# Vision tower with a routed expert layer: another order of the rounds and of the end

### What is the reference?

```python
# x: 32 images, 49 patches each, width 192 (1568 tokens)
h = tok(x)                                    # patch embedding
h = h + retention(layernorm(h))               # L0 attention with a decay mask
h = h + gated_heads(layernorm(h))             # 12 heads of 64, routed by gates
h = h + latent_context_attention(layernorm(h))  # 12 heads of 16, rotary
n = layernorm(h)
probs = softmax(n @ Wr.T)                     # 16 experts
top_p, top_idx = top_k(probs, 2)
for e in range(16):                           # W1: 192 x 768, W2: 768 x 192
    y += gate[e] * (gelu(n @ W1[e] + b1[e]) @ W2[e] + b2[e])
h = h + n + y
```

### What does the change do?

It does four things. The lists of steps of the loop's round and of the last round get another order on TensorE, ScalarE, VectorE and GpSimd, with the same steps; the last round's unread products (`warm`) are placed otherwise. Ahead of the experts TensorE gets 14 unread products after the experts' numbers are known, and 8 more after the rows are scattered. The first expert tile's up-projection stands ahead of the wait for the second tile's rows. The results of the experts lie in memory by partition and chunk: both choices of all tiles of a chunk (5, 5, 4 and 2 tiles) are one run of bytes for each partition, so each chunk is read with one transfer in place of two.

```diff
-BACK = 4
+BACK = (0, 5, 10, 14, TILES)
...
-    token = np.arange(TILES) * P + r[:, None]
-    small[:, C_TOKEN:C_REGION] = np.stack([token, token + TOKENS], -1).reshape(P, 2 * TILES)
+    first_of_tile = np.array([2 * lo + t - lo for lo, hi in zip(BACK, BACK[1:]) for t in range(lo, hi)])
+    second_of_tile = np.array([lo + hi + t - lo for lo, hi in zip(BACK, BACK[1:]) for t in range(lo, hi)])
+    part = np.stack([first_of_tile, second_of_tile], -1).reshape(2 * TILES)
+    small[:, C_TOKEN:C_REGION] = part + 2 * TILES * r[:, None]
...
-            for c in range(BACK):
-                for k in range(2):
-                    r0 = k * TOKENS + c * TB * P
-                    sp.dma_start(back[k][:, c * TB:(c + 1) * TB, :],
-                                 parts[r0:r0 + TB * P, :].rearrange("(t p) d -> p t d", p=P)).then_inc(s_slot[c], 16)
+            parts_of = parts[0:2 * TOKENS, :].rearrange("(p r) d -> p r d", p=P)
+            for c, (lo, hi) in enumerate(PARTS):
+                sp.dma_start(back[:, 2 * lo:2 * hi, :], parts_of[:, 2 * lo:2 * hi, :]).then_inc(s_slot[c], 16)
...
+            def warm(n):
+
+                for _ in range(n):
+                    pe.matmul(PS[0][:, 0:128], ident[:, :], ident[:, :], start=True, stop=True, skip_group_check=True)
+
-            def four(i, last):
+            def four(i, last, first=False):
 
                 for b in (0, 2):
                     hidden(b, 4 * i + b + 1)
+                    if first and b == 0:
+                        turn(1, 16)
                     hidden(b + 1, 4 * i + b + 2)
...
+            pe.wait_ge(s_route, EXPERTS_KNOWN)
+            warm(14)
+            pe.wait_ge(s_scat, 16 * 2 * TILES + 16)
+            warm(8)
             turn(0, 16)
-            turn(1, 16)
-            with pe.Fori(0, QUAD - 1) as i:
+            four(0, False, first=True)
+            with pe.Fori(1, QUAD - 1) as i:
                 four(i, False)
...
-            for c in range(BACK):
-                y0, y1 = (back[k][:, c * TB:(c + 1) * TB, :] for k in range(2))
-                h = h_all[:, c * TB:(c + 1) * TB, :]
-                dve.wait_ge(s_slot[c], 32 * (E // SLOTS) + 32)
+            for c, (lo, hi) in enumerate(PARTS):
+                y0, y1 = back[:, 2 * lo:lo + hi, :], back[:, lo + hi:2 * hi, :]
+                h = h_all[:, lo:hi, :]
+                dve.wait_ge(s_slot[c], 32 * (E // SLOTS) + 16)
...
                 q(*b0)
                 if C:
                     turn_x(2, *c0)
+                q(*b1)
+                if C:
                     turn_x(2, *c1)
                     qkv1(*c0)
                     qkv1(*c1)
-                q(*b1)
+                k(*b0)
                 if C:
                     turn_qk1(*c0)
-                k(*b0)
+                k(*b1)
                 if C:
                     s1(*c0)
                     turn_qk1(*c1)
-                k(*b1)
+                v(*b0)
                 if C:
                     s1(*c1)
+                v(*b1)
+                if C:
                     turn_p1(*c0)
-                v(*b0)
...
-                turn_q(*b1)
-                turn_k(*b0)
+                turn_p(*b0)
                 if C:
                     turn_x(3, *c0)
-                turn_k(*b1)
-                s(*b0)
+                s(*b1)
                 if C:
                     turn_x(3, *c1)
+                pv(*b0)
+                if C:
+                    router(*c0)
+                    router(*c1)
                 turn_x(0, *a0)
-                s(*b1)
+                turn_x(0, *a1)
+                proj(*b0)
                 qk0(*a0)
-                if C:
-                    router(*c0)
-                turn_x(0, *a1)
-                if C:
-                    router(*c1)
-                s0(*a0)
                 qk0(*a1)
                 if C:
                     pe.wait_ge(S["rlg"], c0[1])
                 v0_(*a0)
-                turn_p(*b0)
+                s0(*a0)
+                turn_p(*b1)
                 s0(*a1)
                 if C:
                     pe.wait_ge(S["rlg"], c1[1])
                 v0_(*a1)
-                pv(*b0)
-                turn_p(*b1)
                 o0(*a0)
+                pv(*b1)
+                o0(*a1)
                 if C:
                     ranks(i - 1)
-                o0(*a1)
-                pv(*b1)
-                proj(*b0)
                 proj(*b1)
```

More of the change, by code:

```diff
@@ L246, in vit_tower @@
         token = sb("token", [ET, YE, 1], U32)
-        back = [ring_flat[0:P, TILES * D * k:TILES * D * (k + 1)].rearrange("p (t d) -> p t d", t=TILES) for k in range(2)]
+        back = ring_flat[0:P, 0:2 * TILES * D].rearrange("p (r d) -> p r d", r=2 * TILES)
+        PARTS = list(zip(BACK, BACK[1:]))
         h_all = sb("h_all", [P, TILES, D])
@@ L914, in round_ @@
                     turn_qk1(*c1)
-                k(*b1)
+                v(*b0)
                 if C:
                     s1(*c1)
-                    turn_p1(*c0)
-                v(*b0)
-                if C:
-                    turn_p1(*c1)
-                    pv1(*c0)
                 v(*b1)
                 if C:
-                    turn_om(*c0)
-                    pv1(*c1)
-                    out1(*c0)
+                    turn_p1(*c0)
+                    turn_p1(*c1)
                 turn_q(*b0)
                 if C:
+                    pv1(*c0)
+                turn_q(*b1)
+                turn_k(*b0)
+                if C:
+                    pv1(*c1)
+                turn_k(*b1)
+                if C:
+                    turn_om(*c0)
+                s(*b0)
+                if C:
                     turn_om(*c1)
+                    out1(*c0)
                     out1(*c1)
@@ L937, in round_ @@
                 tok(i + 1, 1)
-                turn_q(*b1)
-                turn_k(*b0)
+                turn_p(*b0)
                 if C:
                     turn_x(3, *c0)
-                turn_k(*b1)
-                s(*b0)
+                s(*b1)
                 if C:
                     turn_x(3, *c1)
-                turn_x(0, *a0)
-                s(*b1)
-                qk0(*a0)
+                pv(*b0)
                 if C:
                     router(*c0)
+                    router(*c1)
+                turn_x(0, *a0)
                 turn_x(0, *a1)
-                if C:
-                    router(*c1)
-                s0(*a0)
+                proj(*b0)
+                qk0(*a0)
                 qk0(*a1)
@@ L996, in last @@
                 turn_x(2, *c0)
+                pe.wait_ge(S["v0"], b1[1])
+                turn_x(2, *c1)
                 pe.wait_ge(S["h2"], c0[1] + 2)
                 q(*b0)
+                pe.wait_ge(S["xnT1"], b0[1])
+                qkv1(*c0)
+                pe.wait_ge(S["xnT1"], b1[1])
+                qkv1(*c1)
                 pe.wait_ge(S["h2"], c1[1] + 2)
                 q(*b1)
-                pe.wait_ge(S["v0"], b1[1])
-                turn_x(2, *c1)
                 pe.wait_ge(S["cq"], b0[1])
                 k(*b0)
[L1005 to L1010, removed]
                 pe.wait_ge(S["rope"], c0[1])
@@ L1013, in last @@
                 turn_qk1(*c0)
+                pe.wait_ge(S["cq"], b1[1])
+                k(*b1)
+                pe.wait_ge(S["q1T"], c0[1])
+                s1(*c0)
                 pe.wait_ge(S["ck"], b0[1])
                 v(*b0)
-                pe.wait_ge(S["q1T"], c0[1])
-                s1(*c0)
                 pe.wait_ge(S["ck"], b1[1])
@@ L1024, in last @@
                 turn_q(*b0)
+                pe.wait_ge(S["sub1"], c0[1])
+                turn_p1(*c0)
                 pe.wait_ge(S["v"], b1[1])
@@ L1030, in last @@
                 turn_k(*b0)
-                pe.wait_ge(S["sub1"], c0[1])
-                turn_p1(*c0)
+                pe.wait_ge(S["p1T"], c0[1])
+                pv1(*c0)
                 pe.wait_ge(S["qT"], b1[1])
@@ L1058, in last @@
                 turn_om(*c1)
+                turn_p(*b0)
+                pe.wait_ge(S["omT"], c1[1])
+                out1(*c1)
+                pe.wait_ge(S["sub"], b1[1])
+                turn_p(*b1)
                 pe.wait_ge(S["pT"], b0[1])
                 pv(*b0)
-                turn_p(*b1)
-                pe.wait_ge(S["omT"], c1[1])
-                out1(*c1)
                 pe.wait_ge(S["pT"], b1[1])
@@ L1094, in last @@
                 turn_qk1(*b0)
+                warm('01')
+                warm('11')
+                pe.wait_ge(S["q1T"], b0[1])
+                ranks(i - 1)
+                warm('11')
+                warm('10')
                 pe.wait_ge(S["rope"], b1[1])
@@ L1126, in last @@
                 turn_om(*b0)
-                warm('01')
+                warm('10')
                 pe.wait_ge(S["om"], 3 * b1[1])
@@ L1136, in last @@
                 warm('01')
+                warm('00')
                 warm('11')
+                warm('01')
                 warm('10')
                 warm('11')
```

(217 more changed lines are left out.)

102 lines of the change are left out of this document (31 added, 71 removed).

### What did one profiled run look like?

The page is one execution under the profiler, slowest core; times in us unless marked ns, Lnnn a source line. Parts: engine busy times, 40 slices in busy tenths (PEclk is TensorE's granted clock), DMA queues, the critical chain, the costliest instruction groups (busy, mean ns, idle before and its releaser), DMA issues.

```text
span 712.0 us, 19191 instructions
## 1 busy us (share of the span) xinstructions
PE 629.9 (88%) x6848; PEld 498.5 (70%) x6848; DVE 428.0 (60%) x1530; ACT 332.0 (47%) x653; POOL 297.2 (42%) x398
## 2 busy tenths in 40 slices
PE   7698999999999999999999897893599999999970
PEld 6557568578568568568568456672599999999970
DVE  3867588588588588588588495546244444444424
ACT  1054534435435345344345253222277777777740
POOL 2521641761762661671671562374133333333220
PEclk9999999999999999999999998997699999999995
DMA  8520010000000001001000389000355355421107
GB/s 308 150 76 19 2 23 16 17 17 17 17 4 30 17 0 34 17 0 34 17 0 0 88 234 319 10 11 27 100 179 173 115 178 177 141 81 42 36 23 203
DMA packets 28706, 52.53 MB, mean 74 GB/s; under 512 B 4427, under 2 KB 19631, under 8 KB 28290
## 3 DMA queue, kind: packets, MB, share of 16 engines
q1 hardware_dynamic: 21272, 40.00, 18.2%
q0 software_dynamic: 5408, 10.35, 4.6%
q10 hardware_dynamic: 1994, 1.76, 0.8%
HBM read 37.97 MB, written 14.13 MB: 73 GB/s over the span
## 4 chain that ended last, share of the span: by engine, by line
PE 66%; DVE 13%; issue 7%; POOL 6%; DMA 5%; SPq 1%; ACT 1%; POOLq 0%; DVEq 0%
PE slot L388 11%; PE slot L372 8%; PE slot L762 7%; PE slot L693 6%; PE slot L377 5%; PE slot L831 5%; PE slot L767 4%; PE slot L718 3%; PE slot L700 3%; PE slot L686 3%; PE slot L875 3%; POOL expert_rows L1466 3%; PE slot L823 2%; DMA b<-in_w_last 2%; PE slot L863 2%
## 5 line engine op out<-in xcount | busy, mean ns | idle before, releaser
L1388 POOL TENSOR_SCALAR mv<-mv 98x2 f32<-98x2 f32 x32 | 7.6, 236 | 204.3 <-DVE mv L1624 204.3
L465 POOL DMA_INDIRECT expert_parts<-ye,token x40 | 39.8, 996 | 121.1 <-DVE ye L553 114.1
L762 PE MATMUL slot<-ring,xnT 128*113 128x384 f32 x192 | 73.0, 502 | 3.5 <-DVE ring L1600 1.9
L533 DVE COPY pT<-ring 128x1152 f32 x40 | 32.3, 807 | 63.8 <-PE slot L377 60.5
L372 PE MATMUL slot<-xeT,pT 128*128 128x128 f32 x480 | 63.4, 283 | 0.0
L372 PEld LDWEIGHTS slot<-xeT,pT 128*128 128x128 f32 x480 | 58.9, 195 | 2.4
L1171 ACT ACTIVATE xnT<-slot 96x196 f32<-96x196 f32 (+1 forms) x64 | 19.1, 329 | 73.1 <-PE slot L686 37.0
L762 PEld LDWEIGHTS slot<-ring,xnT 128*113 128x113 f32 x192 | 31.0, 179 | 25.1 <-issue 5.7
L767 PE MATMUL slot<-ring,xnT 64*113 64x384 f32 x192 | 44.5, 538 | 0.0
L388 PE MATMUL slot<-pr 128*128 128x192 f32 x240 | 42.4, 327 | 0.0
L388 PE MATMUL slot<-qT,pr 128*128 128x192 f32 x240 | 42.3, 326 | 0.0
(11 more groups left out here) (210 smaller groups left out, 1545.5 us busy)
## 6 DMA issues: line engine op xcount, KB each, us to landing
ring<-in_w SPq DMA_DIRECT2D x16, 579.0 KB
ring<-in_w SPq DMA_DIRECT2D x16, 576.0 KB
expert_rows<-blank SPq DMA_DIRECT2D x16, 394.1 KB
x_in<-in_x SPq DMA_DIRECT2D x16, 294.0 KB, 2.9
xe<-expert_rows POOLq DMA_DIRECT2D x40, 97.0 KB, 3.2
ring<-expert_parts SPq DMA_DIRECT2D x8, 294.0 KB
ring<-in_w_moh SPq DMA_DIRECT2D x1, 1742.0 KB, 10.9
b<-in_b SPq DMA_DIRECT2D x1, 1536.0 KB, 6.2
```

What stands on the lines that cost most here:

```text
L465: pool.indirect_dma_start(out=parts, out_offset=bass.IndirectOffsetOnAxis(ap=token[:, b, 0:1], axis=0), in_=ye[:, b, :], in_offset=None).t ...
L533: dve.tensor_copy(w1[n].unsqueeze(1), ring[:, bass.ds(slot_of(e), 1), 0:W1C]).then_inc(s_w1, 1)
L762: pe.matmul(PS[hf][0:G, b * BANK:b * BANK + n], xnT[1][:, hf, 128 * b:128 * b + G], w_moh[:, c0:c0 + n], start=True, stop=False, skip_grou ...
```

### How long did it take before?

| | |
|---|---|
| time, median of 3 runs | 714.9 us (712.1 to 716.52) |
| profiled execution, own time | 713.67 us |
| its span | 712.0 us |
| TensorE busy | 629.9 us (88%) |
| VectorE busy | 428.0 us (60%) |
| ScalarE busy | 332.0 us (47%) |
| GpSimd busy | 297.2 us (42%) |
| HBM read, written | 37.97 MB, 14.13 MB |

### What was predicted before the run?

TensorE, busy 295.05 of 310 us, was taken to bound the rounds, a wait for rows the experts' start, read and additions the end. 6 + 3 + 3 + 4 = 16 us gave 700 us against 714.9, range 691 to 712.

### What happened to the run time?

Slower: a run takes 4.2% more time than it did.

The changed kernel takes 743.98 us (median of 4 runs, 741.18 to 745.51) against 713.5 us before (711.7 to 716.52). The ratio is 1.0415, 95% interval 1.0385 to 1.0446: 4% slower. The profiled execution has a span of 743.9 us against 712.0 us. The forecast was 700 us, faster. Each ratio of an experiment is to runs of the kernel before that were taken beside it (medians 712.75 or 715.3 us). Ratios go by fast runs alone, while a time is the median of all runs of a kernel, some of which were slow, so the two can differ by a few microseconds.

A forecast was written before the change was run, and what follows sets the result against it.

The forecast's parts named there:

- The rounds: 6 us won: Loop's rounds: with the router ahead of the projection and both products qk0, about 6 of TensorE's 15 us are won.
- the sum: Whole kernel: 6 us rounds, 3 last round, 3 ahead of the experts, 4 end, 16 us in all; forecast 700 us.
- The wait that the forecast named: Loop's rounds, TensorE: the largest wait, six times 1.0 us for the router's logits, which the new order was to shorten.
- The other side: Loop's rounds: TensorE waits 4 us more for VectorE or GpSimd in each of six, ending at 729 us; slower 0.09.
- Ahead of the experts: 3 us: Before the expert tiles: up-projection fills the 2.65 us wait for the second tile's rows; unread products cost nothing; 3 us won.
- the half microsecond of the forecast: Ahead of the experts: unread products where TensorE idles may, with a higher clock, save a further half microsecond.
- The end: 4 us: Results' way back: one long-run transfer per chunk takes 3 us off the read, a two-tile last chunk 1 us off additions.
- The last round: 3 us: Last round, a chain across engines: reordering it wins 3 us, a guess with no row of its own.

### Why was the prediction wrong?

The kernel became 4.2% slower (ratio 1.0415), not 2% faster. The main cause is the new order of the loop's rounds. With the old lists of the rounds put back and all else kept as changed, it took 711.2 us, a ratio of 0.9979 (0.9950 to 1.0008) to the kernel before. In the profiled executions the kernel is 31.9 us longer: 3.1 us in round 0, which runs the same lists, 24.85 us in the first five rounds of the loop, 6.2 us in the sixth, and 0.9 us in the last round, less 1.5 us ahead of the experts and 1.7 us at the end.

**The rounds: 6 us won was forecast, about 31 us were lost (1.0415 less 0.9979 of 713 us).** The step that failed took TensorE's granted clock as given and put new waits at nothing. The clock read 1.00 in the old rounds, and the sum asked only which waits the new order would take away. The wait that the forecast named, six times 1.0 us for the router's logits, did go. But the new order gathers turns and narrow products of 49 x 17 behind the wide ones, with a wait of 1.15 us for GpSimd's v_aug (the second attention's values) among them. There the clock fell to 1.2 GHz (granted clock 0.50) in four of the five rounds that were measured one by one. Those rounds take 58.2 to 61.0 us; the one that kept 2.4 GHz takes 56.5 us, and the old order 54.3 us. Over the five, the products got 14.5 us longer and the idle time grew by 10.3 us, of 24.85 us in all.

**That the clock is a cause and not just a sign is shown by a run.** Five unread products of 128 x 128, put into that wait in each round, kept the clock up in four of the five rounds cut, and the time was 726.6 us in place of 743.98 us: about 19 us by the ratios, with work added and nothing taken away. Twelve, eight of them in that wait and four ahead of the next such product, kept it up in every round cut, and cost more than five (729.0 us, a ratio of 1.0235 to the kernel before, against 1.0144). Forty products of 49 x 17 in the same place left TensorE next to no idle time there that the profile shows, and its clock still fell: it read 0.54 over 15 us, and the kernel took 769.6 us.

The clock reads 0.50 or 1.00 wherever a short stretch lies clear of a change. The Trainium skill, TensorE: Matmul & The Clock Gate, section "What's actually happening", names the same two levels, and its section "HAM oscillation — how this bites in real kernels" puts a fall down to waits of TensorE. The trace agrees on the levels; on the cause the run with forty narrow products speaks against waits alone in this case, since the clock fell with TensorE counted as busy. The same page of the Trainium skill, section "Terms", gives the penalty of time spent throttled (`throttle_active_nc0_time_ns`) as that time multiplied by one less the ratio. The mean clocks of the four rounds (0.94, 0.94, 0.92 and 0.92) stand for 34 us at half the clock, and by that rule of the Trainium skill this is, as an estimate, a penalty of 17 us; the trace shows 14.5 us.

**The other side was named, with the smaller part of the mechanism.** The forecast's strongest way to a slower kernel was 4 us more of waiting per round, 729 us in the end. The waits grew by 2.1 us per round; the clock added 2.7 to 4.6 us in each round in which it fell. The chance of 0.09 for slower was too small for a change that reorders four engines in a loop where TensorE is 95% busy: there was little to win and much to upset.

**Waits are what is left.** With the clock held by five unread products of 128 x 128, a round still takes 56.45 us against 54.3 us. In the trace 1.1 us of this is the products in the filled wait for v_aug; the rest is waits for the normed rows (0.9 and 0.8 us), the probabilities (0.8 us) and the rotated queries (0.7 us), less the waits of the old order. No run isolates their source. Two moves of a single step each made it worse: with one wide product moved behind the turns the kernel took 768.8 us, and with GpSimd's rotations put ahead of its roots, the five products kept, it took 766.7 us. In both, TensorE waited 2.4 to 2.7 us for ScalarE's exponentials in the round that was read, and the granted clock of that round was 0.90 and 0.87.

**Ahead of the experts: 3 us was forecast, and 2.9 us came where the clock stayed up, by a sum with other terms.** With the clock up there (old rounds put back), the stretch from the first turn to the first down-projection shrank from 10.34 to 7.47 us. The wait of 2.65 us for the second tile's rows did go, as forecast. The clock gave more than the half microsecond of the forecast: the first half of the first tile's up-projection took 1.58 us in place of 2.77 us. And two waits of 0.68 us came that the sum did not have, for VectorE's copy of each tile ahead of its first product. In the changed kernel as it stands the stretch shrank only to 8.87 us, as the clock fell there between 541 and 543 us: the first tile's up-projection took 1.65 us in its second half, the second tile's 0.94 us.

**The end: 4 us was forecast, 2.0 us came.** From the end of VectorE's work on the last expert result to the end of the span are 18.9 us with the old rounds put back and 19.1 us in the changed kernel, in place of 20.9 us. The reads are faster (the first chunk's 735 KB land 5.3 us after their issue, where 588 KB took 4.9 us), but the step that failed is what ends last: the sum had a read and two additions, and the chain of the changed kernel has the second chunk's read of 7.45 us and six additions. From the first chunk's landing on, VectorE's eight additions stand nearly without a gap, 7.9 us in all, so by this trace a faster read of the later chunks would bring little; no run tested that.

**The last round: 3 us was forecast without a row, and its worth stays open.** From its first turn to the first turn of an expert tile it took 103.3 us before, 104.4 us with the old rounds put back and 104.2 us in the changed kernel, but 94.0 to 103.4 us in five other profiled runs with the same order of steps in it. With the old rounds put back the three smaller parts together win 3.8 us in the profile, the stretch before the loop loses 3.8 us in that execution, at a granted clock of 0.50 from 34 to 40 us, and the timed runs show no clear gain (0.9979, interval 0.9950 to 1.0008).

### What carries over to other kernels?

When steps of a nearly full TensorE are reordered, look at what the new order puts side by side, not only at the waits: around a stretch of narrow products and turns the clock went from 2.4 to 1.2 GHz here, and that cost more than the waits did (14.5 against 10.3 us over five rounds). Read the granted clock round by round; the round that escaped the fall gave the price in the first trace. A few wide unread products in a wait are a cheap test for it. The lists of this kernel, ordered together, did not bear one step being moved alone: both such moves made it slower.

### What did the runs show of the hardware that was not expected?

TensorE's clock fell while the profile counted TensorE as busy: with forty unread products of 49 x 17 in the wait it read 15.00 of 15.00 us busy at a granted clock of 0.54, after 4 us at 1.00 with 3.96 us busy. Five products of 128 x 128 in the same wait kept it at 1.00 in four of five rounds. In the changed kernel the same loop body ran once at 1.00 and four times at 0.92 to 0.94, so rounds with the same instructions differed by up to 4.5 us. Why one round escaped stays open.
